# Cross attention with its batches interleaved on TensorE, and a shared expert cut into 384 + 320 units

## The diff under test

In the cross attention the batches overlap in TensorE's order; the new order is the loop below. PSUM banks are given out by a table instead of fixed halves. The normed rows of batches 0 and 1 are made by GpSimd in two steps instead of by VectorE in one. x comes back in four loads per batch instead of one. The first value weights are loaded late in this stage and split in it, by ScalarE (high) and GpSimd (low), so the self attention starts without that split.

```diff
+            keys_and_queries(0)
+            normed_x(0)
+            scores(0)
+            for n in range(NB):
+                if n:
+                    mixed(n - 1)
+                if n >= 2:
+                    normed_rows(n - 2)
+                if n:
+                    normed_x(n)
+                if n + 1 < NB:
+                    keys_and_queries(n + 1)
+                attention(n)
+                if n + 1 < NB:
+                    scores(n + 1)
+            mixed(LAST)
+            normed_rows(NB - 2)
+            next_projection()
+            normed_rows(LAST)
...
+            def normed(n):                                        # GpSimd, batches 0 and 1
...
+                    step(h_row(n, i), HS[:, row], rms[:, n % 2, i:i + 1].to_broadcast([P, D]), ALU.mult)
+                    nc.gpsimd.tensor_tensor(h_row(n, i), h_row(n, i), ln1b[:], ALU.mult).then_inc(pool_h, 1)
...
+            of_x(0)
+            for n in range(NB):
+                if n + 1 < NB:
+                    low_feat(n + 1)
+                if n >= 2:
+                    normed(n - 2)
+                if n:
+                    of_x(n)
+                    of_x1(n - 1)
...
-            pool.wait_ge(ld_raw[1], 16)
-            split(1, flat_v, 0)
```

```diff
+SHARED = [3 * P, 2 * P]
+REST = NSH * I - sum(SHARED)
...
+                    if rest(n, c):
+                        for j in range(DC):
...
+                            nc.tensor.matmul(bank[:], w_hi, h_hi, start=j == 0, stop=False)
+                            nc.tensor.matmul(bank[:], w_hi, h_lo, start=False, stop=False)
+                            last = nc.tensor.matmul(bank[:], w_lo, h_hi, start=False, stop=j == DC - 1)
+                        last.then_inc(pe_u, 1)
...
+                        if rest(n, c):
+                            nc.tensor.matmul(ps_d[i % 2][:], h_hi, w_hi, start=False, stop=False)
+                            last = nc.tensor.matmul(ps_d[i % 2][:], h_hi[0:REST], w_lo[0:REST], start=False, stop=True)
```

More of the change, by code:

```diff
@@ L40 @@
 IT = [(0, 128), (128, 128), (256, 96)]
+SHARED = [3 * P, 2 * P]
+REST = NSH * I - sum(SHARED)
+assert 2 * REST == P
 UNITS = (T * TOPK + E * (P - 1)) // P
@@ L43 @@
 EW = GU + DN
-WARM = EW + GU
+SGU = [2 * DC * SHARED[0], 2 * DC * SHARED[1] + DC * P]
+SAT = [0, SGU[0] + DN]
+WARM = EW + SGU[0]
+assert SAT[1] + SGU[1] + DN == NSH * EW and WARM + 2 * SGU[1] <= EW + 3 * GU
 SLOTS = 3
@@ L63, in matmul3, with high_qk, low_qk, counting @@
     return nc.tensor.matmul(out, lhs[1], rhs[0], start=False, stop=stop)
+def high_qk(nc, qkT, corner, m, bank):
+    w, scale = slice(P if m == 0 else 0, S), SCALE if m == 0 else 1.0
+    nc.scalar.mul(corner[:, m, :], bank[:, 0:P], scale)
+    return nc.scalar.mul(qkT[0][:, m, w], bank[:, w], scale)
+def low_qk(nc, qkT, m, bank):
+    w = slice(P if m == 0 else 0, S)
+    return nc.vector.scalar_tensor_tensor(out=qkT[1][:, m, w], in0=bank[:, w], scalar=SCALE if m == 0 else 1.0,
+                                          in1=qkT[0][:, m, w].bitcast(F32), op0=ALU.mult, op1=ALU.subtract)
+def counting(sem):
+    counters = []
+    def count(name):
+        counters.append(sem(name))
+        return counters[-1]
+    return counters, count
+def placing(nc, slab):
+    place = [slab]
+    def at(name, shape, dt=F32):
+        t = nc.alloc_sbuf_tensor_at(name, shape, dt, offset=place[0])
+        place[0] += 4 * math.prod(shape[1:])
+        return t
+    return at
+def constants(nc, sem, ident, causal, neg_half, eps):
+    made = sem("const_made")
+    with nc.Block() as block:
+        @block.gpsimd
+        def _(pool):
+            nc.gpsimd.memset(ident[:], 0.0).then_inc(made, 1)
+            nc.gpsimd.memset(causal[:], 0.0).then_inc(made, 1)
+            nc.gpsimd.memset(neg_half[:], -0.5).then_inc(made, 1)
+            nc.gpsimd.memset(eps[:, 0, :], LN_EPS).then_inc(made, 1)
+            nc.gpsimd.memset(eps[:, 1, :], RMS_EPS).then_inc(made, 1)
+            pool.wait_ge(made, 5)
+            nc.gpsimd.affine_select(out=ident[:], in_=ident[:], compare_op=ALU.not_equal, fill=1.0, base=0,
+                                    pattern=[[-1, P]], channel_multiplier=1).then_inc(made, 1)
+            nc.gpsimd.affine_select(out=causal[:], in_=causal[:], compare_op=ALU.is_ge, fill=MASKED, base=0,
+                                    pattern=[[-1, P]], channel_multiplier=1).then_inc(made, 1)
 def high_qk(nc, qkT, corner, m, bank):
@@ L466, in self_attention @@
+def self_attention(nc, sem, ps, ident, causal, HS, hT, slab, raw, ld_raw, wqk_0, wv_or_qk, qkT, corner, wqk, wv, wo,
+                   whole, split_w):
     STEPS = 2 * NB
@@ L480, in self_attention @@
         p_last = sb("p_last", [P, P])
-        wv_or_qk = [sb(f"wv_or_qk_{s}", [P, 2 * DC * HD], F32R) for s in ("hi", "lo")]
-        wqk_s = [[w[:].rearrange("p (m c n) -> p m c n", m=2, c=DC) for w in pair] for pair in (wqk_0, wv_or_qk)]
-        wv_s = [w[:].rearrange("p (c n) -> p c n", c=DC) for w in wv_or_qk]
+        wqk_s = [[w.rearrange("p (m c n) -> p m c n", m=2, c=DC) for w in pair] for pair in (wqk_0, wv_or_qk)]
+        wv_s = [w.rearrange("p (c n) -> p c n", c=DC) for w in wv_or_qk]
         wo_s = [sb(f"wo_{s}", [P, 2, D], F32R) for s in ("hi", "lo")]
@@ L514, in self_attention @@
         CHUNKS_AFTER_JOB = [range(0), range(0, 6), range(6, 14), range(14, HP_CHUNKS)]
-        flat_qk = [wqk_0, [w[:] for w in wv_or_qk]]
+        flat_qk = [wqk_0, wv_or_qk]
         flat_v = flat_qk[1]
@@ L576, in _ @@
             pool.wait_ge(pool_0, 1)
-            pool.wait_ge(ld_raw[1], 16)
-            split(1, flat_v, 0)
+            for counter in (pool_hi, pool_lo):
+                nc.gpsimd.sem_inc(counter, EARLY)
             for buf in oT + wo_s:
@@ L840, in _ @@
             for half in range(2):
-                sp.dma_start(warm[:, half * EW:half * EW + GU].bitcast(F32), split_w[half][:, 0:GU]).then_inc(ld_w, 16)
+                sp.dma_start(warm[:, half * EW:half * EW + SGU[0]].bitcast(F32), split_w[half][:, 0:SGU[0]]).then_inc(ld_w, 16)
             for pad in pad_rows:
@@ L991, in shared_expert @@
         at = placing(nc, slab + 4 * WARM)
-        gate_up = lambda w: w.rearrange("p (m c i) -> p m c i", m=2, c=DC)
-        wgu_1 = [at(f"wgu_1{s}", [P, GU], F32R) for s in ("hi", "lo")]
-        wgu_s = [[gate_up(warm[:, half * EW:half * EW + GU]) for half in range(2)], [gate_up(w[:]) for w in wgu_1]]
+        gate_up = lambda w, k: w[:, 0:2 * DC * SHARED[k]].rearrange("p (m c i) -> p m c i", m=2, c=DC)
+        wgu_1 = [at(f"wgu_1{s}", [P, SGU[1]], F32R) for s in ("hi", "lo")]
+        wgu_s = [[gate_up(warm[:, half * EW:half * EW + SGU[0]], 0) for half in range(2)], [gate_up(w[:], 1) for w in wgu_1]]
+        w_rest = [w[:, 2 * DC * SHARED[1]:SGU[1]].rearrange("p (c i) -> p c i", c=DC) for w in wgu_1]
+        rest = lambda n, c: n >= NBLK and c == NI - 1
         wdn_s = [sb(f"wdn_{s}", [P, NI, D], F32R) for s in ("hi", "lo")]
@@ L1053, in load_down @@
                     sp.dma_start(wdn_s[half][:].rearrange("p c n -> p (c n)").bitcast(F32),
-                                 split_w[half][:, k * EW + GU:(k + 1) * EW]).then_inc(ld_dn, 16)
+                                 split_w[half][:, SAT[k] + SGU[k]:SAT[k] + SGU[k] + DN]).then_inc(ld_dn, 16)
             def load_ring(half, columns):
@@ L1062, in _ @@
             for half in range(2):
-                sp.dma_start(wgu_1[half][:].bitcast(F32), split_w[half][:, EW:EW + GU]).then_inc(ld_gu, 16)
+                sp.dma_start(wgu_1[half][:].bitcast(F32), split_w[half][:, SAT[1]:SAT[1] + SGU[1]]).then_inc(ld_gu, 16)
             sp.wait_ge(pe_u, NI * NBLK)
@@ L1130, in down @@
                         pe.wait_ge(dve_acc, ST * n + i - 1)
-                    for c, (_, w) in enumerate(IT):
-                        last = matmul3(nc, ps_d[i % 2][:], [h[0:w, c, i * P:(i + 1) * P] for h in hh[n % 2]],
-                                       [x[0:w, c, :] for x in wdn_s], c == 0, c == NI - 1)
+                    for c in range(NI):
+                        h_hi, h_lo = [h[:, c, i * P:(i + 1) * P] for h in hh[n % 2]]
+                        w_hi, w_lo = [x[:, c, :] for x in wdn_s]
+                        if rest(n, c):
+                            nc.tensor.matmul(ps_d[i % 2][:], h_hi, w_hi, start=False, stop=False)
+                            last = nc.tensor.matmul(ps_d[i % 2][:], h_hi[0:REST], w_lo[0:REST], start=False, stop=True)
+                        else:
+                            last = matmul3(nc, ps_d[i % 2][:], (h_hi, h_lo), (w_hi, w_lo), c == 0, c == NI - 1)
                     last.then_inc(pe_d, 1)
@@ L1140, in _ @@
                     pe.wait_ge(ld_gu, 32)
-                for c, (i0, w) in enumerate(IT):
+                for c in range(NI):
                     q = NI * n + c
@@ L1144, in _ @@
                         pe.wait_ge(dve_p, q - 1)
+                    if rest(n, c):
+                        for j in range(DC):
```

(51 more changed lines are left out.)

380 lines of the change are left out of this document (379 added, 1 removed).

## What the kernel has to compute

```python
# cross attention, per batch; x and the context have 512 rows
query = ctx @ Wq.T + bq; key = ctx @ Wk.T + bk           # 256 -> 128
attention = softmax(query @ key.T, axis=-1)              # 512 x 512
x = x + layernorm(x) @ attention.T
# block: h = rmsnorm(layernorm(x), ln1_w) feeds wq, wk, wv of the self attention
...
shared = silu(t @ sg_w.T) * (t @ su_w.T) @ sd_w.T        # SI = 704
out = x + routed + shared
```

## Baseline

| what | before |
|---|---|
| time, median of 3 runs | 2255.21 us (2255.14 to 2257.68) |
| profiled execution: its time, its span | 2254.28 us, 2252.5 us |
| PE, DVE, ACT, POOL busy over the span | 95%, 51%, 31%, 43% |
| PE busy and granted clock, 0 to 25 us | 11.11 us, 1.00 |
| 25 to 50 us | 23.53 us, 0.80 |
| 50 to 75 us | 19.59 us, 0.86 |
| 75 to 100 us | 20.25 us, 0.86 |
| 100 to 125 us | 19.60 us, 0.93 |
| 125 to 150 us | 18.75 us, 0.89 |
| 150 to 175 us | 20.47 us, 0.84 |
| PE busy 1350 to 1375, 1425 to 1450 us | 22.87 us, 22.46 us |
| POOL, one op on 128x512: copy with a broadcast operand, difference of two tiles | 1042 ns, 1293 ns |

### One profiled run, no edit

How to read it: one execution, slowest core, us unless ns; L and a number is a source line. 1 busy time by engine, 2 the same in 40 slices (tenths; PEclk the granted TensorE clock), 3 DMA queues, 4 the chain that set the end, 5 groups by cost and what they waited for, 6 DMA issues and landing times. The chain is left out here.

```text
span 2252.5 us, 39751 instructions
## 1 busy us (share of the span) xinstructions
PE 2147.4 (95%) x11914; PEld 1871.3 (83%) x11915; DVE 1152.5 (51%) x2528; ACT 699.8 (31%) x1831; POOL 967.2 (43%) x1021
## 2 busy tenths in 40 slices
PE   6879999999999999999996999989999999999997
PEld 5768898888888888888884767779999999999996
DVE  5745646464664646465566476533333334333332
ACT  5533434343443434343344211112222222222221
POOL 1225454553545455354525024434444444444442
PEclk9889999999999999999997999999999999999998
DMA  3113344343334334343415210176686676667443
GB/s 133 64 47 104 123 155 152 112 172 119 142 125 155 126 135 167 117 145 121 155 70 208 88 66 29 38 248 160 160 231 162 164 197 188 159 183 207 85 79 52
DMA packets 139828, 300.65 MB, mean 133 GB/s; under 512 B 16704, under 2 KB 16704, under 8 KB 137472
## 3 DMA queue, kind: packets, MB, share of 16 engines
q1 hardware_dynamic: 114528, 241.25, 30.4%
q0 software_dynamic: 24960, 58.21, 13.5%
q10 hardware_dynamic: 288, 0.53, 0.1%
HBM read 177.51 MB, written 122.42 MB: 133 GB/s over the span
## 5 line engine op out<-in xcount | busy, mean ns | idle before, releaser
L568 POOL TENSOR_TENSOR chunk_hi<-chunk_raw,zero 128x512 fp32r<-128x512 f32 x153 | 159.4, 1042 | 243.4 <-DMA chunk_raw<-in_whole 243.4
L1422 POOL DMA_INDIRECT out<-y,sidx x111 | 177.4, 1598 | 68.8 <-issue 47.0
L570 POOL TENSOR_TENSOR chunk_raw<-chunk_raw,chunk_hi 128x512 fp32r<-128x512 f32 x153 | 197.8, 1293 | 12.0
L786 DVE TENSOR_TENSOR pT_lo<-ps,pT_hi 128x384 fp32r<-128x384 f32 (+2 forms) x256 | 111.2, 455 | 176.5 <-ACT pT_hi L727 172.6
L1572 DVE TENSOR_TENSOR prod<-ps,silu 128x352 f32<-128x352 f32 x111 | 58.2, 525 | 271.0 <-PE ps L63 237.8
L758 DVE SCALAR_TENSOR_TENSOR HS<-ps,rinv,HS 128x512 f32<-128x512 f32 x260 | 176.8, 741 | 2.8 <-PE ps L63 2.8
L1429 POOL TENSOR_TENSOR carry<-ident 128x1 f32<-128x1 f32 x214 | 43.2, 202 | 295.6 <-DVE gidx L1578 198.0
L716 ACT ACTIVATE prob<-ps,negmax 128x512 f32<-128x512 f32 (+3 forms) x256 | 131.6, 527 | 110.2 <-DVE negmax L747 110.2
L61 PE MATMUL ps<-wv_or_qk_hi,hT_hi 128*128 128x256 f32 x512 | 146.3, 286 | 8.3 <-POOL wv_or_qk_lo L563 8.3
L1567 DVE TENSOR_SCALAR y<-ps,weight_of 128x512 f32<-128x512 f32 x111 | 83.3, 751 | 134.9 <-PE ps L63 130.4
L61 PE MATMUL ps<-ring,xT_0hi 128*128 x448 | 150.3, 336 | 0.8 <-DMA ring<-split_weights 0.8
(11 more groups left out here) (297 smaller groups left out, 6100.3 us busy)
## 6 DMA issues: line engine op xcount, KB each, us to landing
ring<-split_weights SPq DMA_DIRECT2D x240, 272.0 KB
chunk_raw<-in_whole SPq DMA_DIRECT2D x153, 256.0 KB, 2.6
split_weights<-chunk_hi SPq DMA_DIRECT2D x153, 256.0 KB, 2.4
split_weights<-chunk_raw SPq DMA_DIRECT2D x153, 256.0 KB, 2.6
xg<-in_wqk SPq DMA_DIRECT2D x16, 512.0 KB, 3.6
x<-in_x SPq DMA_DIRECT2D x4, 1024.0 KB, 5.5
xg<-in_wv SPq DMA_DIRECT2D x8, 512.0 KB, 3.4
x_spill<-x SPq DMA_DIRECT2D x4, 1024.0 KB, 3.9
```

Of the source, the lines that this page charges most:

```text
L568: nc.gpsimd.tensor_tensor(chunk_hi[k][:], chunk_raw[k][:], zero[:].to_broadcast([P, CH]), ALU.add).then_inc(chunk_high, 1)
L570: nc.gpsimd.tensor_tensor(chunk_raw[k][:].bitcast(F32R), chunk_raw[k][:], chunk_hi[k][:].bitcast(F32), ALU.subtract).then_inc(chunk_low, 1)
L786: nc.vector.tensor_tensor(pT[1][:, 0:split, w], ps_t[k % 2][:, 0:split * P].rearrange("p (j t) -> p j t", t=P), pT[0][:, 0:split, w].bitca ...
L1422: nc.gpsimd.indirect_dma_start(out, bass.IndirectOffsetOnAxis(ap=sidx[q][:], axis=0), y[q][:], None, bounds_check=T + P - 1, oob_is_err=Tr ...
```

## A guess before measuring

In the cross attention no engine was taken as full, TensorE waiting in each batch's chain; in the shared expert GpSimd's lane masks set the down tiles' pace. Savings of 19 + 4 + 2 + 5 = 30 us gave 2225 us, range 2208 to 2241.

## On the chip

The kernel now needs 1.6% less time.

| | before | after |
|---|---|---|
| median | 2255.64 us (4 runs) | 2220.45 us (2215.5 to 2221.47, 4 runs) |
| ratio | | 0.9841, 95% interval 0.9825 to 0.9856 |
| span of the profiled execution | 2252.5 us | 2218.8 us |
| first value product of the self attention | 154.53 us | 130.80 us |
| first product of the shared expert | 1243.63 us | 1220.52 us |

The marks part the 33.7 us of the two spans. The cross attention with its tail gave 23.7. The self attention and second norm lost 0.6 (1089.1 us became 1089.7). The shared expert gave 10.2 (245.1 became 234.9), and 0.3 came from behind it.

The account below looks back on a forecast made before the run.

Parts of the forecast that it names:

- the new order's cross attention is shorter by 19 us, with batches 26 us apart: Cross attention: another batch's work fills each wait, a batch takes 26 us instead of 31.7, saving about 19 us.
- VectorE, put at 21 us a batch: Cross attention: VectorE needs some 21 us a batch, so 24 us a batch was estimated at best.
- The stall behind GpSimd's rows, put at 2 to 3 us in a batch: Cross attention: GpSimd's rows of two batches stand ahead of the next layer norm's statistics; 2 to 3 us of stall allowed.
- the lowered clock is the larger part of what a batch lost: Cross attention: of 31.7 us a batch over about 22 of work, the clock of 0.80 to 0.93 costs more than 7.3 us of waits.
- the value weights' early split is worth 4 us: First value weights: of TensorE's 8.3 us of waiting 4 us go; a barrier and the last rows' splits remain.
- 2 us more come from a better clock behind it: Behind the wait for the first value weights: a better clock saves 2 us more.
- the down tiles of the shared expert gain nothing: Shared expert with table batches between: GpSimd's lane masks pace down tiles at 3.26 us, so eight products wait just as long.
- of 14.5 us of products in the shared expert only 5 arrive: Shared expert: 64 products go away, 14.5 us at 0.226, but most won't arrive; 5 us counted.
- The longer chain of its SiLU: Shared expert's packed tile: SiLU can't start before all its products, so the next table waits longer.

## Review

### Why the prediction came out as it did

The kernel took 2220.45 us, where 2225 was forecast with 2208 to 2241 around it. The main cause is the new order of the cross attention: alone, with the early value split, it takes the kernel from 2253.98 to 2230.48 us, because TensorE does another batch's work where it waited: the last of the four batches reaches its first probability product at 102.98 us instead of 123.90. No run parts the order from what came with it (normed rows on GpSimd, other loads and PSUM banks), so the order itself as the cause is read from the traces. The packed shared expert alone takes the kernel to 2242.52 us. Step by step:

- **That the new order's cross attention is shorter by 19 us, with batches 26 us apart.** Right in kind. The sum took 17 us between the batches (three times the 5.7 us between 31.7 and 26) and 2 in the tail. Measured, the last batch's first probability product starts 20.9 us earlier, and the tail behind it lost 1.2 us (27.8 us instead of 30.6, less the 4.0 of the early value split), 19.7 us in all. That the term came out within a microsecond is in part luck: two misses of 3 to 4 us cancel, and the same stage differs by as much between two executions (the old cross attention ended at 154.53 us in one trace and, unchanged, at 150.52 in another). VectorE, put at 21 us a batch, was busy for 23.0 between two such products in the old order and for 17.3 in the new one, where GpSimd makes the rows of two batches. The products are 20.0, 25.9 and 22.3 us apart, but these gaps lack 24 products and 16 transposes that now stand ahead of the first and behind the last; with these counted in a batch takes about 25 us by my estimate. The stall behind GpSimd's rows, put at 2 to 3 us in a batch, is at most 0.8 us in one batch. GpSimd's timeline of the changed kernel, and VectorE's line that the statistics need:

```profile
63.53 1.04 POOL L635 TENSOR_TENSOR xg<-HS,rms 128x512 f32<-128x512 f32 x1
64.66 1.30 POOL L674 TENSOR_TENSOR xg<-xg,ln1b 128x512 f32<-128x512 f32 x1
65.90 0.21 POOL L635 TENSOR_TENSOR rstd<-mv,eps 128x4 f32<-128x4 f32 x1
66.19 1.01 POOL L635 TENSOR_TENSOR rstd<-rstd,neg_half 128x4 f32<-128x4 f32 x1
...
67.83 0.20 POOL L644 TENSOR_TENSOR shift<-shift,rstd 128x4 f32<-128x4 f32 x1
...
91.02 0.20 POOL L635 TENSOR_TENSOR rstd<-mv,eps 128x4 f32<-128x4 f32 x1 [1.92 <-DVE mv L901]
```

```profile
64.69 0.38 DVE L901 BATCH_NORM_AGGREGATE mv<-st 128x2 f32<-128x6 f32 x4
```

  The third batch's statistics stand right behind the rows (the last 64.66 to 65.96), the layer norm behind them, and TensorE waited 1.45 us until 69.00. VectorE had their input ready at 65.07, and GpSimd began at 65.90, so the rows held them up by 0.8 us. A batch later GpSimd itself waited 1.92 us for VectorE, so there the rows were in nobody's way.

- **That the lowered clock is the larger part of what a batch lost.** This step failed. It gave the clock all that was left of 31.7 us a batch over 22 us of work, after the 7.3 us of waits (in three batches) for VectorE's normed rows. But two more waits of the old order stand in that rest, the second of them in four batches:

```profile
PE ps L250 <- DVE hT_lo L395: 5.7, 3, 2.1
...
PE ps L290 <- ACT space_hi L316: 2.7, 4, 0.7
```

  With them TensorE waits some 5 us a batch, more than the 4 to 5 that are left for the clock. And of these not all came back: with products that nothing reads put into the old order's waits, the clock was 1.00 from 25 to 125 us and a batch still took 28.95 us, 2.3 us less than the mean of 31.25. Up to the last batch's first probability product that is 7.3 us, where the new order brings 20.9. A faster product only led sooner to the same wait for VectorE or ScalarE. The step didn't harm the sum, as the 26 us a batch were not worked out from it. That the granted clock falls behind waits is seen in the old order (0.80 to 0.93 in stretches of 25 us) and not with the waits filled. The Trainium skill, page "TensorE: Matmul & The Clock Gate", Part 1 (the HAM clock gate), says of it that throttled is the default and activity releases the throttle. This trace agrees: behind a wait of 5.04 us the first value products of the changed kernel start 0.21 us apart, and from 134.8 us on 0.12.

- **That the value weights' early split is worth 4 us.** Right as far as shown: with that split alone put back the first value product started at 134.84 us instead of 130.80, and the kernel took 2222.77 us, 2.3 us more, with intervals that overlap.

- **That 2 us more come from a better clock behind it.** This failed. TensorE waits 5.0 us at the start of the self attention even now, and its first products run at the lower clock until 134.8 us, 4.0 us long; before it was until 158.0, 3.5 us long. The stretch from the first value product to the shared expert's first product grew by 0.6 us.

- **That the down tiles of the shared expert gain nothing.** Right: with the routing table's products between them they come every 3.23 to 3.27 us as before, and with a ninth product put back in each the kernel took 2220.53 us, with waits shorter by what that product takes. The step missed one thing: the eight products aren't shorter. Where no table follows, a tile takes 2.22 us where nine took 2.06, since the product over 64 partitions breaks the pace of 0.23 us.

- **That of 14.5 us of products in the shared expert only 5 arrive.** Right in kind, mis-sized: 10.2 us arrived. The packed tile (the last 64 units' up and gate columns side by side) drops 12 products, 2.7 us at 0.226. The longer chain of its SiLU was counted as a loss of about as much again at the next table. It cost less: the table behind the packed tile waits 0.76 us, and the next one 1.15 instead of 1.34. Each of the four steps of the second half became 2.3 us shorter, up to the last table of the last step, 9.1 us in all; 0.9 came in the first half, which no run takes apart. The down tiles behind the last table bring nothing, as TensorE waits for GpSimd behind them: from the last table to the routed experts' first transposes it was 17.9 us (1470.86 to 1488.74) and is 17.7 (1437.73 to 1455.38).

The terms of 19, 4, 2 and 5 us thus stand beside 19.7 (order and tail, 23.7 less 4.0), 4.0, a loss of 0.6 and 10.2. The spans differ by 33.7 us where the sum was 30: 5 us too little for the shared expert and 2.6 too much for a better clock partly cancel.

### What to carry to other kernels

Where an engine waits in a chain of several engines, filling the wait with work that is needed can be worth more than the clock that the wait costs (here 20.9 us against 7.3); to tell the two apart, put products that nothing reads into the waits and see how much comes back. Compare stretches that hold the same work: a distance between two marks also shrinks when work is moved out from between them. Before counting products that a change takes away, look for what follows each tile: where another engine sets the pace behind it, a shorter tile becomes a longer wait. Read the tile's time and not the number of its products. And a wait that is made longer at one place may be taken off the next; count the chain over a whole step, not place by place.

### What the runs showed of the hardware

Work whose result nothing reads made a kernel faster: with 16 added products in most batches and 22 at the end of the stage, the old order took 2246.9 us instead of 2253.98. A product over 64 partitions among products over 128 cost more than its share: a down tile of eight with one such took 2.22 us, one of nine, three of them over 96 partitions, 2.06. On GpSimd the power function on a tile of 128x4 took 1.01 us, where an addition or multiplication of the same size took 0.20, so that each power in a batch's statistics costs as much as a multiplication of 128x512 (1.04 us).
